# Slot weights by probability matmuls and a last unit weighted while it is split

## The diff under test

`pw` uses the probabilities as PE weights (32 columns for each of the four batches, side by side in the bank) with the one-hot as the moving operand; DVE multiplies by a mask of the row's expert, and a new stage `pv` sums over the rows with three float32 matmuls, one for each slot tile, which wait for that product; DVE copies the result to `pslot`. In the last unit slot tiles 1 and 2 are each split by two batches into four `yt` stages, whose weighting ACT does as the scale of its move to float16 and DVE as the scalar of the subtraction; `ca` becomes three stages. The mask tile is built otherwise at the start (`pgrid`, `pbatch`, `prow`).

```diff
 # order of PE (excerpts)
-dph.0.1.3 dpl.0.1.3 pw.0.0 yt.0.0.0
+dph.0.1.3 dpl.0.1.3 pw.0.0 pv.0.0 yt.0.0.0
-pw.0.1 qk.0.1.0 qk.0.1.1 v.0
+pw.0.1 qk.0.1.0 qk.0.1.1 pv.0.1 v.0
-pw.1.0 dph.1.1.2 dpl.1.1.2 dph.1.1.3
+pw.1.0 dph.1.1.2 dpl.1.1.2 pv.1.0 dph.1.1.3
-pw.1.1 down.1.1.0 down.1.1.1 up.1.1.3
+pw.1.1 down.1.1.0 down.1.1.1 pv.1.1 up.1.1.3
-down.1.1.6 down.1.1.7 yt.1.1.1 yt.1.1.2 yt.1.1.3 ca.1.1 cb.1.1.0
+down.1.1.6 down.1.1.7 yt.1.1.1 yt.1.1.2 ca.1.1.0 yt.1.1.3 yt.1.1.4 ca.1.1.1 ca.1.1.2 cb.1.1.0
 # order of DVE (excerpts)
-qk.0.1.0 qk.0.1.1 pw.0.1 v.0
+qk.0.1.0 qk.0.1.1 pw.0.1 pv.0.1 v.0
-yl.1.0.1 yl.1.0.2 pw.1.1 cb.1.0.0
+yl.1.0.1 yl.1.0.2 pw.1.1 pv.1.1 cb.1.0.0
-yt.1.1.0 yl.1.1.0 yt.1.1.1 yt.1.1.2 yl.1.1.1 yt.1.1.3 yl.1.1.2 yl.1.1.3 cb.1.1.0
+yt.1.1.0 yl.1.1.0 yl.1.1.1 yl.1.1.2 yl.1.1.3 yl.1.1.4 cb.1.1.0
 # ACT, yt
+                    if scaled(s):
+                        wait_ready(act, s)
+                        wait_taken(act, ("pv", l, g))
+                        rows = weighted(s)[1]
+                        for i in range(rows.start, rows.stop):
+                            full, p, hi, _ = by_batch(s, i)
+                            ins = act.activation(hi, full, ACT.Copy, scale=p)
 # DVE, pw, pv and yl
                     if n == 0:
                         dve.wait_ge(consts_made, 2)
+                        link(dve.tensor_reduce(prow[:, :], pgrid[:, :, :].rearrange("p i e -> p e i"), AX.X, ALU.max))
                     wait_ready(dve, s)
-                    dve.tensor_tensor(pm, bank(s)[:, 0:GB * KT * 2 * E], pmask[:, :], ALU.mult).then_inc(taken(s), 1)
+                    dve.tensor_tensor(pm[:, 0:SLOTS].rearrange("p (e c) -> p e c", e=E),
+                                      bank(s)[:, 0:SLOTS].rearrange("p (e c) -> p e c", e=E),
+                                      prow[:, :].unsqueeze(2).broadcast_to([P, E, CAP]), ALU.mult).then_inc(taken(s), 1)
+                elif kind == "pv":
+                    wait_ready(dve, s)
+                    dve.tensor_copy(pslot[:, parity(*s[1:]), :].rearrange("p (b k) -> p b k", k=KT),
+                                    bank(s)[:, 0:KT * GB].rearrange("p (k b) -> p b k", b=GB)).then_inc(taken(s), 1)
                     wait_taken(dve, s)
-                    link(dve.tensor_reduce(pslot[:, parity(l, g), :], pm.rearrange("p (s a) -> p s a", a=2 * E), AX.X, ALU.add))
...
+                            ins = dve.scalar_tensor_tensor(out=lo, in0=full, scalar=p, in1=hi, op0=ALU.mult, op1=ALU.subtract)
+                        ins.then_inc(taken(("yt",) + s[1:]), 1)
 # PE, pw and pv
-                    for i in range(GB):
-                        for k in range(KT):
-                            o = (i * KT + k) * 2 * E
-                            for t in range(TT):
-                                last = mm(m[:, o:o + 2 * E], oh[:, parity(*s[1:]), TT * i + t, k * P:(k + 1) * P],
-                                          p16[:, TT * i + t, :, :], start=(t == 0), stop=(t == TT - 1))
+                    for t in range(TT):
+                        for i in range(GB):
+                            row = P // GB * i
+                            last = mm(m[row:row + P // GB, 0:SLOTS], p16[:, TT * i + t, :, :],
+                                      oh[:, parity(*s[1:]), TT * i + t, 0:SLOTS], start=(t == 0), stop=(t == TT - 1))
+                elif kind == "pv":
+                    wait_taken(pe, ("pw",) + s[1:])
+                    for k in range(KT):
+                        last = mm(m[:, k * GB:(k + 1) * GB], pm[:, k * P:(k + 1) * P], pbatch[:, :], start=True, stop=True)
```

More of the change, by code:

```diff
@@ L69 @@
              ("xe", 0), ("xe", 1), ("xe", 3), ("xe", 4), ("xe", 5)}
-MISC = ("wc", "rx", "rl", "bt", "xt", "lg", "ps", "pw", "dph", "dpl", "yt", "cb", "qk", "v", "ox", "oT", "wo")
+MISC = ("wc", "rx", "rl", "bt", "xt", "lg", "ps", "pw", "pv", "dph", "dpl", "yt", "cb", "qk", "v", "ox", "oT", "wo")
 def stages(text):
@@ L82 @@
 lg.0.1.0 xt.0.3 up.0.0.5 lg.0.1.1 down.0.0.2 down.0.0.3 down.0.0.4 ps.0.1 up.0.0.6 up.0.0.7 down.0.0.5
[L83 to L88, removed]
+dph.0.1.0 dpl.0.1.0 dph.0.1.1 dpl.0.1.1 down.0.0.6 dph.0.1.2 dpl.0.1.2 dph.0.1.3 dpl.0.1.3 pw.0.0 pv.0.0
+yt.0.0.0 down.0.0.7 up.0.1.0 yt.0.0.1 yt.0.0.2 up.0.1.1 up.0.1.2 down.0.1.0 cb.0.0.0 cb.0.0.1 cb.0.0.2
+up.0.1.3 up.0.1.4 down.0.1.1 cb.0.0.3 down.0.1.2 xt.1.0 down.0.1.3 qk.0.0.0 qk.0.0.1 pw.0.1 qk.0.1.0 qk.0.1.1
+pv.0.1 v.0 up.0.1.5 up.0.1.6 yt.0.1.0 down.0.1.4 down.0.1.5 up.0.1.7 v.1 down.0.1.6 down.0.1.7 xt.1.1 yt.0.1.1
+yt.0.1.2 qk.1.0.0 qk.1.0.1 qk.1.1.0 qk.1.1.1 sc.0.0 sc.0.1 v.2 cb.0.1.0 cb.0.1.1 sc.0.2 sc.0.3 cb.0.1.2 sc.0.4
+v.3 av.0.0 sc.0.5 sc.0.6 cb.0.1.3 sc.0.7 av.0.1 sc.1.0 sc.1.1 av.0.2 sc.1.2 xt.1.2 sc.1.3 av.0.3 sc.1.4 sc.1.5
 av.1.0 av.1.1 sc.1.6 sc.1.7 v.4 qk.2.0.0 ox.0 sc.2.0 sc.2.1 av.1.2 sc.2.2 oT.0 qk.2.0.1 qk.2.1.0 qk.2.1.1
@@ L98 @@
 up.1.0.4 down.1.0.2 xt.2.3 up.1.0.5 lg.1.1.1 down.1.0.3 down.1.0.4 up.1.0.6 down.1.0.5 ps.1.1 up.1.0.7
[L99 to L102, removed]
+down.1.0.6 dph.1.1.0 down.1.0.7 dpl.1.1.0 dph.1.1.1 dpl.1.1.1 pw.1.0 dph.1.1.2 dpl.1.1.2 pv.1.0 dph.1.1.3
+dpl.1.1.3 yt.1.0.0 yt.1.0.1 up.1.1.0 up.1.1.1 yt.1.0.2 up.1.1.2 pw.1.1 down.1.1.0 down.1.1.1 pv.1.1 up.1.1.3
+cb.1.0.0 cb.1.0.1 cb.1.0.2 cb.1.0.3 up.1.1.4 down.1.1.2 up.1.1.5 down.1.1.3 down.1.1.4 up.1.1.6 down.1.1.5
+up.1.1.7 yt.1.1.0 down.1.1.6 down.1.1.7 yt.1.1.1 yt.1.1.2 ca.1.1.0 yt.1.1.3 yt.1.1.4 ca.1.1.1 ca.1.1.2
+cb.1.1.0 cb.1.1.1 cb.1.1.2 cb.1.1.3
 """)
@@ L122 @@
 yt.1.0.2 down.1.1.0 up.1.1.2 up.1.1.3 down.1.1.1 up.1.1.4 down.1.1.2 up.1.1.5 down.1.1.3 up.1.1.6 down.1.1.4
-down.1.1.5 up.1.1.7 yt.1.1.0 down.1.1.6 down.1.1.7 yt.1.1.1 yt.1.1.2 yt.1.1.3
+down.1.1.5 up.1.1.7 yt.1.1.0 down.1.1.6 down.1.1.7 yt.1.1.1 yt.1.1.2 yt.1.1.3 yt.1.1.4
 """)
@@ L128 @@
 ln1.0.3 xt.0.2 lnx.0.3 ln2.0.3 xt.0.3 lg.0.1.0 lg.0.1.1 c1.0.1 c2.0.1 ps.0.1 dpl.0.1.0 dpl.0.1.1 sm.0.0
[L129 to L139, removed]
+dpl.0.1.2 dpl.0.1.3 pw.0.0 pv.0.0 yt.0.0.0 sm.0.1 yl.0.0.0 yt.0.0.1 yt.0.0.2 yl.0.0.1 yl.0.0.2 cb.0.0.0
+cb.0.0.1 ln1.1.0 cb.0.0.2 lnx.1.0 ln2.1.0 cb.0.0.3 xt.1.0 ln1.1.1 qk.0.0.0 qk.0.0.1 qk.0.1.0 qk.0.1.1 pw.0.1
+pv.0.1 v.0 yt.0.1.0 yl.0.1.0 lnx.1.1 ln2.1.1 xt.1.1 yt.0.1.1 yt.0.1.2 yl.0.1.1 yl.0.1.2 qk.1.0.0 qk.1.0.1
+qk.1.1.0 qk.1.1.1 cb.0.1.0 cb.0.1.1 ln1.1.2 lnx.1.2 ln2.1.2 cb.0.1.2 cb.0.1.3 ln1.1.3 xt.1.2 v.4 ox.0 qk.2.0.0
+lnx.1.3 qk.2.0.1 qk.2.1.0 qk.2.1.1 wo.0 ox.1 ln2.1.3 xe.2.0 v.5 xe.2.1 ox.2 xt.1.3 wo.1 ln1.2.0 qk.3.0.0
+qk.3.0.1 qk.3.1.0 qk.3.1.1 wo.2 ox.3 lnx.2.0 ln2.2.0 wo.3 ln1.2.1 xt.2.0 lnx.2.1 ln2.2.1 ox.4 lg.1.0.0 xt.2.1
+lg.1.0.1 c1.1.0 c2.1.0 ox.5 wo.4 xe.6.0 ps.1.0 wo.5 xe.6.1 ln1.2.2 ox.6 xe.7.0 lnx.2.2 xe.7.1 ln2.2.2 ox.7
+wo.6 xt.2.2 sm.1.0 lg.1.1.0 wo.7 ln1.2.3 lnx.2.3 ln2.2.3 xt.2.3 lg.1.1.1 c1.1.1 c2.1.1 ps.1.1 dpl.1.1.0
+dpl.1.1.1 pw.1.0 pv.1.0 dpl.1.1.2 dpl.1.1.3 yt.1.0.0 sm.1.1 yl.1.0.0 yt.1.0.1 yt.1.0.2 yl.1.0.1 yl.1.0.2
+pw.1.1 pv.1.1 cb.1.0.0 cb.1.0.1 cb.1.0.2 cb.1.0.3 yt.1.1.0 yl.1.1.0 yl.1.1.1 yl.1.1.2 yl.1.1.3 yl.1.1.4
+cb.1.1.0 cb.1.1.1 cb.1.1.2 cb.1.1.3
 """)
@@ L231, in macaron_program @@
         prob = sb("prob", [P, GT, E])
-        p16 = sb("p16", [P, GT, 2, E], f16)
+        p16 = sb("p16", [P, GT, 4, E], f16)
         sel = sb("sel", [P, TT, GB, E], f16)
@@ L236, in macaron_program @@
         ohT = sb("ohT", [P, 2, GB * TT, KT, P], f16)
-        pmask = sb("pmask", [P, GB * KT * 2 * E])
+        pgrid = sb("pgrid", [P, P // E, E])
+        prow = sb("prow", [P, E])
+        pbatch = sb("pbatch", [P, GB])
+        pm = sb("pm", [P, SP_])
         pslot = sb("pslot", [P, 2, GB * KT])
@@ L377, in weighted, with scaled, by_batch @@
             _, l, g, k = stage
-            if (l, g) == units[-1] and k >= KT - 1:
-                half = k - (KT - 1)
-                return KT - 1, slice(half * GB // 2, (half + 1) * GB // 2)
+            if (l, g) == units[-1] and k:
+                half = (k - 1) % 2
+                return (k + 1) // 2, slice(half * GB // 2, (half + 1) * GB // 2)
             return k, slice(0, GB)
+        def scaled(stage):
+            return stage[1:3] == units[-1] and stage[3] > 0
+        def by_batch(stage, i):
+            _, l, g, _ = stage
+            k, rows = weighted(stage)
+            j = i - rows.start
+            return (bank(("yt",) + stage[1:])[:, j * P:(j + 1) * P], pslot[:, parity(l, g), i * KT + k:i * KT + k + 1],
+                    y16[:, 0, i, k * P:(k + 1) * P], y16[:, 1, i, k * P:(k + 1) * P])
         def weighted_in(stage):
@@ L521, in _ @@
             pool.memset(oh[:, :, :, SLOTS:], 0.0)
-            pm = pmask[:, :].rearrange("p (b k a e) -> p b k a e", b=GB, k=KT, a=2)
-            link(pool.memset(pmask[:, :], 1.0))
-            link(pool.affine_select(out=pm, in_=pm, pattern=[[0, GB], [P, KT], [0, 2], [-CAP, E]],
+            pool.memset(pm[:, SLOTS:], 0.0)
+            pool.memset(p16[:, :, 2:, :], 0.0)
+            link(pool.memset(pgrid[:, :, :], 0.0))
```

(61 more changed lines are left out.)

## The program it belongs to

```
y     = relu(buf @ W1 + b1) @ W2 + b2          # buf: (expert, batch, slot, feature)
y_tok = y[e_flat, b_idx, pos_c]                # each token's own slots
y_tok = y_tok * keep[..., None] * p_flat[..., None]
out   = y_tok.reshape(B, T, K, C).sum(axis=2)
x     = x + 0.5 * out
```

## Where the time went without the edit

| | |
|---|---|
| median of the runs | 195.01 us |
| the profiled execution: own time / span | 193.25 / 191.4 us |
| busy PE / DVE / ACT / POOL | 92% / 73% / 78% / 34% |
| chain that ended last | PE 61%, DVE 26%, DMA 5% |
| L616, ACT move of 128x160 f32 | 32 times, mean 401 ns |
| L1077, PE, weights 32 wide, 256 columns, f32 | 256 records of mean 388 ns, 20.3 us busy in all |
| L1007, PE, weights 128 wide, 160 columns, f32 | 256 records of mean 304 ns, 40.1 us busy in all |

### One profiled run, no edit

The page is one execution under the profiler, slowest core; times in us unless marked ns, Lnnn a source line. Parts: engine busy times, 40 slices in busy tenths (PEclk is TensorE's granted clock), DMA queues, the critical chain, the costliest instruction groups (busy, mean ns, idle before and its releaser), DMA issues.

```text
span 191.4 us, 5891 instructions
## 1 busy us (share of the span) xinstructions
PE 176.2 (92%) x2253; PEld 140.5 (73%) x2253; DVE 140.1 (73%) x400; ACT 150.0 (78%) x357; POOL 64.7 (34%) x102
## 2 busy tenths in 40 slices
PE   7976886999999999988999998989999999999962
PEld 7955786889988957554675565545599998999952
DVE  0999979887867698928666699799888578850262
ACT  3788698769686879997979999989978687956830
POOL 8907519000000006874575577778400000000000
PEclk9999999999999999999999999999999999999999
DMA  5999910260006499469656946624400008021003
GB/s 142 318 321 324 226 26 0 52 116 0 3 0 212 115 243 289 109 172 231 183 137 188 261 118 182 172 54 86 82 3 0 3 0 168 0 62 53 0 5 110
DMA packets 34284, 22.82 MB, mean 119 GB/s; under 512 B 14248, under 2 KB 31184, under 8 KB 34256
## 3 DMA queue, kind: packets, MB, share of 16 engines
q1 hardware_dynamic: 34112, 22.44, 45.6%
q10 hardware_dynamic: 144, 0.00, 0.0%
HBM read 14.05 MB, written 5.24 MB: 101 GB/s over the span
## 4 chain that ended last, share of the span: by engine, by line
PE 61%; DVE 26%; DMA 5%; issue 3%; SPq 3%; ACT 1%; DVEq 0%; POOL 0%; POOLq 0%
PE psB L1007 16%; PE psB L1077 5%; DVE xn L723 4%; PE psS L888 4%; PE psB L983 4%; PE psS L889 4%; PE psS L890 4%; PE psS L1060 3%; DMA qk_parts<-qk 3%; DVE stats L710 3%; PE psB L898 2%; PE psB L1016 2%; PE psB L1098 2%; PE psB L1079 2%; DMA stack<-qk_parts 2%
## 5 line engine op out<-in xcount | busy, mean ns | idle before, releaser
L554 POOL TENSOR_SCALAR_AFFINE_SELECT amat<-amat 128x512 f32<-128x512 f32 x64 | 44.4, 697 | 59.8 <-ACT amat L637 58.6
L637 ACT ACTIVATE amat<-psS 128x768 f32<-128x768 f32 x64 | 49.2, 817 | 4.6 <-PE psS L1062 4.0
L608 ACT ACTIVATE hid<-psS,biasT 128x160 f32<-128x160 f32 x128 | 39.5, 400 | 10.4 <-PE psB L1007 8.2
L1007 PE MATMUL psB<-hid,w 128*128 128x160 f32 x256 | 40.1, 304 | 0.7 <-issue 0.5
L1007 PEld LDWEIGHTS psB<-hid,w 128*128 128x128 f32 x256 | 35.6, 190 | 1.4 <-issue 0.9
L888 PE MATMUL psS<-xe,w 128*128 128x160 f16 x128 | 27.2, 233 | 1.3 <-DVE xe L343 1.3
L890 PE MATMUL psS<-xe,w 128*128 128x160 f16 x128 | 27.2, 233 | 0.0
L889 PE MATMUL psS<-xe,w 128*128 128x160 f16 x128 | 27.2, 233 | 0.0
L1077 PE MATMUL psB<-amat,vst 128*32 128x256 f32 x256 | 20.3, 388 | 0.5 <-DVE x L857 0.4
L1060 PE MATMUL psS<-stack 64*128 64x256 f16 x128 | 15.8, 277 | 1.3 <-DMA stack<-qk_parts 1.2
L723 DVE TENSOR_SCALAR xn<-x,meanvar,rstd 128x128 f32<-128x128 f32 x40 | 16.3, 470 | 0.4
(11 more groups left out here) (151 smaller groups left out, 355.2 us busy)
## 6 DMA issues: line engine op xcount, KB each, us to landing
qk_parts<-qk SPq DMA_DIRECT2D x16, 256.0 KB, 4.7
stack<-qk_parts SPq DMA_DIRECT2D x16, 256.0 KB, 3.8
stack<-qk_parts SPq DMA_DIRECT2D x32, 128.0 KB, 3.9
amat<-in_L_ffn_W SPq DMA_DIRECT2D x8, 256.0 KB, 5.3
w<-in_L_ffn_W SPq DMA_DIRECT2D x8, 256.0 KB, 5.4
x<-in_L_attn_hidden_states SPq DMA_DIRECT2D x4, 256.0 KB, 4.7
out<-x SPq DMA_DIRECT2D x8, 128.0 KB, 1.9
amat<-in_L_attn_Wq SPq DMA_DIRECT2D x1, 128.0 KB, 4.5
```

The lines of the kernel that those rows point to most:

```text
L554: pool.affine_select(out=d, in_=d, pattern=[[0, 2], [0, 2], [1, P]], compare_op=ALU.is_ge, fill=0.0, base=0, channel_multiplier=-1).then_i ...
L608: ins = act.activation(hid[:, n % 2, c, :], psS[:, wide_slot(s) + c // 2, (c % 2) * GS:(c % 2 + 1) * GS], ACT.Relu, bias=biasT[:, e * HC + ...
L637: act.activation(amat[:, n % A_RING, :, :], psS[:, wide_slot(s):wide_slot(s) + 2, 0:T + P], ACT.Square)\
L1007: ins = mm(bank(s)[:, 0:GS], w2[:, e, c, :], hid[:, n % 2, c, :], start=(c == 0), stop=(c == HC - 1))
```

## Forecast, written ahead of the run

It took PE, hardly resting in the FFN stages, and an end chain through DVE, ACT and PE as bounds. Terms 1.2 + 0.3 + 0 + 0.6 - 1.1 gave plus 1.0, taken as 0.7: 195.7 us, range 193.6 to 197.8.

## Measured

Run time went up by 2.9%.

The changed kernel is slower: 200.44 us median of 11 runs (198.56 to 201.26) against 194.33 us of the kernel before (10 runs, 192.96 to 195.73), a ratio of 1.0294, 95% interval 1.0251 to 1.0337. The forecast of 195.7 us with a range up to 197.8 us missed. The profiled execution took 200.32 us, its span is 198.6 us; the span before was 191.4 us.

The account below looks back on a forecast made before the run.

Parts of the forecast that it names:

- The tail: End of the last unit: half tiles pipelined through ACT and DVE start the sums at 186.05 instead of 187.16, minus 1.1 us.
- The second unit: DVE's product stands behind four qk splits: plus 0.3 us, the rest hidden in the wait for the attention's loads.
- The first unit: Transposes after the probabilities wait for DVE's xe copies, prow reduction and product, starting near 41.8 instead of 40.53: plus 1.2 us.
- The third unit: Two gathers cover the wait for DVE's product: 0 us.
- The fourth unit: Last unit: DVE is in products and subtractions until about 167.9, PE's two downs end near 167.5: plus 0.6 us.
- The size of `pv` and `pw`: Probabilities on PE: 24 matmuls (0.76 us) become eight, about 0.4 us, plus three float32 matmuls, about 0.4 us.

## Afterwards

### Why the prediction was wrong

The main cause of the slowdown is that PE waits between two of its own stages: the new matmuls that sum the slot weights (`pv`) need a product that DVE makes from the matmuls just before (`pw`), and in three of four units nothing was left for PE to do meanwhile. The waits are 1.10, 1.93 and 0.46 us, 3.5 us in all, and the longest was followed by 3.4 us at half clock, which did not come when the wait was filled with other matmuls. With the same instructions and only `pv` placed later, these waits and the half clock went and the kernel took 195.04 us, ratio 1.0071 to the time before, in place of 1.0294. The rest of the loss comes with the added stage itself: with the last unit's part of the change alone the kernel took 192.50 us, 2.5 us less than with `pv` placed later (of which 0.74 us is a wait for ACT that placing it later brought in).

- **The tail.** Forecast: minus 1.1 us, because ACT and DVE weight and split half tiles in a pipeline while PE combines the others. It held, somewhat larger: from ACT's last bias move to the first sum into x the time fell from 5.23 to 3.75 us, 1.5 us less, and with the tail alone changed the kernel took 192.50 us against 193.69 us, ratio 0.9935. In the profile of the whole change 0.9 us of this was lost again in the last stores, which the forecast had not counted on. The cause of that is open: each of the five traces with the longer end has a packet of instructions among the stores, the other three have none.
- **The second unit, the step that failed.** Forecast: the product stands behind four qk splits of DVE, "plus 0.3, the rest hidden in the wait for the attention's loads". The length of the wait and its hiding were both wrong. Measured: plus 2.8 us up to the next stage (1.93 of waiting, 0.66 of `pv`, 0.2 of other gaps), and 1.6 us more in the half clock behind it. Little of it was hidden: PE had waited 1.1 us for those loads in the attention's third batch, that wait was 0 after, and 0.6 us of it came back two batches later. With `pv` moved later in this unit alone the kernel took 196.60 us (ratio 1.0162). The wait could have been worked out from the trace before: DVE's splits of this stage take 0.69 us each and follow PE's qk matmuls by an ACT move, and DVE came to its own product 1.5 us after PE had gone on (59.93 against 58.47). With 0.5 us for the new product that is about 2 us.
- **The clock.** The forecast had no term for it. The granted clock was 0.50 for 3.4 us, from 1.35 us after the wait's end on; with 32 extra matmuls in the wait it stayed full and the same work was done 1.6 us sooner (medians of whole runs: 198.68 against 199.83 us, intervals overlapping a little). The Trainium skill, "TensorE: Matmul & The Clock Gate", section "What's actually happening", says that TensorE's clock is held at half as the default and that recent activity releases it; the trace agrees, since filling the wait with work that computes nothing kept the clock at 1.00.
- **The first unit.** Forecast: plus 1.2 us, by xe copies, a reduction of `prow` and the product, with `pv` of 0.4 us. Measured: plus 1.7 us. The mechanism was right; the reduction took 0.37 us and not 0.2, and `pv` 0.67 us to the next stage.
- **The third unit.** Forecast: 0, since two gathers cover the product. They cover the wait (none is seen), but `pv`'s own matmuls are PE work that the shorter `pw` does not make up for: plus 0.9 us.
- **The fourth unit.** Forecast: plus 0.6 us for the wait. Measured: plus 1.3 us, 0.46 of it the wait and the rest mainly `pv`. The forecast's own figures give more than it added up: DVE free at 167.9, 0.5 us for the product and 0.4 us for `pv` make 168.8 for the next stage, which had started at 167.81, so plus 1.0.
- **The size of `pv` and `pw`.** Both are in the groups of the changed kernel (line, engine, operation, count, busy us, mean ns, then idle before):

```profile
L1011 PE MATMUL psB<-oh,p 128*32 128x320 f16 x32 | 1.8, 304 | 0.0
...
L1016 PE MATMUL psB<-pbatch,pm 128*128 128x4 f32 x24 | 3.2, 251 | 3.5 <-DVE pm L840 3.5
```

`pw` was put at 0.4 us and took 0.46 us (a quarter of 1.8), down from 0.76. `pv` was put at 0.4 us and took 0.80 us, although it moves only four columns: three float32 matmuls are six records here, each with a weight load of 128 columns. Four `pv` of 0.66 us to the next stage are 2.6 us; four shorter `pw` give back about 0.9 (0.39 us to the next stage in place of 0.61, read in the second unit).

The sum by the profiles: 1.7 + 2.8 + 1.6 - 0.5 (attention) + 0.9 + 1.3 - 1.5 (tail) = 6.3 us at the first of the last sums. These are the steps of one comparison of start times, so they must add up to the 6.3 us of the trace (0.2 us at the start and 0.2 us that the second, shorter `pw` gave back cancel). With the 0.9 us of the last stores the two profiled spans differ by 7.2 us. The ratio of the timed runs, 1.0294, is 5.7 us.

### What to carry to other kernels

A stage of the bottleneck engine that needs another engine's answer to the stage just before it is a round trip, and its place in the order is worth more than its work: the same instructions took 1.0294 of the time before with `pv` right behind, and 1.0071 with `pv` some stages later, a difference of 2.2%. The new stages themselves, so placed, cost about 1.3%. To price such a stage, read where the other engine will be in its own order at that time, and count both the wait and the stage's own instructions, weight loads included. Where the wait cannot be moved, look at the granted clock behind it, since that has a price too.

### What the runs showed of the hardware

A PE wait of 1.93 us was followed by 3.4 us at half clock in both traces of the changed kernel (in the first of them PE was busy 1.57 of the 3.5 us around it), and by none where the wait was filled or moved; the waits of 1.10 and 0.46 us were not followed by one. Nor was a wait of 1.8 us for loads, with PE busy 1.23 of the 3.0 us around it, in the second of these traces; what tells the two apart is not shown.

Eight matmuls of 320 columns with weights 32 wide, in four column groups, took 0.46 us where one lasts 0.30 us; the eight matmuls of 320 columns with weights 128 wide just before them took 1.25 us. The Trainium skill, "TensorE: Matmul & The Clock Gate", section "Part 3: Packing small matmuls — row/col tiling", says that matmuls in different parts of the array run at the same time; the trace agrees. Matmuls of four columns in float32 were far from free: six records with their 128-column loads took 0.80 us.
